# Two rounds of a graph layer in one reading of the matrix: eight load slots for row block 0, two second-round banks, no side blocks

## The diff under test

Row block 0 gets four more load slots, which lie in the space of x1 (not yet written then), so that its sixteen chunks use eight slots; every later load uses the four of before. The side blocks are given up: each row block loads its own chunk 0 in its own phase. Row block 0 has twelve chunks that come again, and four that come again only to be counted, after all else (a phase of their own). The bank of the second-round sums becomes two, used in turn, and ScalarE copies each of them out. The x1 of row block 0 is made ahead of the first visit of phase 1. The early units are in other places, some of twice the size; the low parts of h are made at other visits of phase 0; two rows of the tail change places, and ScalarE makes the fp8 of chunks 9, 11 and 13 of row block 0.

```diff
+MORE_SLOTS = 4
...
-SIDE_ROWS = tuple(range(2, RB - 1))
-FIRST_GROUPS = {0: (2, 3, 4, 5, 6)}
-AGAIN_AT = {9: [(0, 0, "count")], 10: [(0, 1, "count"), (0, 2, "count")],
-            11: [(0, 3, "count"), (0, 14, "count"), (0, 15, "count")],
+SIDE_ROWS = ()
+SIDES_FROM = 3
+FIRST_GROUPS = {0: (1, 2, 3, 4, 5, 6)}
+AGAIN_AT = {11: [(0, 2, "again"), (0, 3, "again")],
             12: [(0, 4, "again"), (0, 5, "again"), (0, 6, "again")],
             13: [(0, 7, "again"), (0, 8, "again"), (0, 9, "again")],
             14: [(0, 10, "again"), (0, 11, "again")], 15: [(0, 12, "again"), (0, 13, "again")]}
-MADE_BY_SCALAR = (9, 10, 11)
-
-EARLY_UNITS = [(2, 5, 0, 0), (2, 11, 0, 1), (2, 14, 1, 1),
-               (3, 11, 0, 2), (3, 14, 1, 2), (4, 3, 2, 2),
-               (4, 11, 0, 3), (4, 14, 1, 3), (5, 3, 2, 3), (5, 6, 3, 3),
-               (5, 11, 1, 4), (5, 14, 2, 4), (6, 3, 3, 4), (6, 6, 4, 4),
-               (6, 11, 1, 5), (6, 14, 2, 5), (7, 3, 3, 5), (7, 6, 4, 5), (7, 9, 5, 5)]
+END_COUNTS = [(0, c, "count") for c in (0, 1, 14, 15)]
+MADE_BY_SCALAR = (9, 11, 13)
+
+EARLY_UNITS = [(2, 10, 0, (0, 1)), (2, 14, 1, (1,)), (3, 11, 1, (2,)), (3, 14, 2, (2,)),
+               (4, 11, 1, (3,)), (4, 14, 2, (3,)), (5, 3, 3, (3,)), (5, 11, 1, (4,)), (5, 14, 2, (4,)),
+               (6, 3, 3, (4,)), (6, 11, 1, (5,)), (6, 14, 2, (5,)), (7, 3, 3, (5,)), (7, 7, 4, (4, 5)),
+               (8, 3, 5, (5,)), (8, 11, 2, (6, 7)), (9, 5, 3, (6, 7)), (10, 5, 4, (6, 7))]
 UNPACK_LEAD = 2
-
-VECTOR_LOW_BEFORE = {12: (3, 4, 5, 6), 15: (7,)}
-
-TAIL_ROWS = (2, 3, 4, 5, 6, 7, 1, 8, 14, 9, 0, 10, 11, 12, 13, 15)
+FIRST_OF_ROW_0 = [u[2] for u in EARLY_UNITS].index(0)
+
+SCALES_AFTER = {1: 1, 3: 2, 5: 3}
+VARIANCES_AFTER = {1: 2, 3: 3}
+LOW_AFTER = {0: (0,), 3: (1, 2), 4: (3,), 6: (4,), 8: (5,), 10: (6,), 13: (7,)}
+
+TAIL_ROWS = (2, 3, 4, 5, 6, 7, 1, 8, 14, 9, 0, 10, 11, 12, 15, 13)
 TAIL_FLAG = 6
 
 
 def x1_places(phase):
 
-    return {"neigh": 0, "z": 1, "bias": 3, "swish": 3, "low": 5} if phase == 1 else \
-        {"neigh": 1, "z": 2, "bias": 5, "swish": 5, "low": 8}
+    if phase in (1, RB):
+        return {"neigh": -1, "z": -1, "bias": 0, "swish": 0, "low": 1}
...
+    if row == RB:
+        return END_COUNTS
...
-VISITS = [Visit(n, at, *v) for n in range(RB) for at, v in enumerate(phase_visits(n))]
+VISITS = [Visit(n, at, *v) for n in range(RB + 1) for at, v in enumerate(phase_visits(n))]
...
-AGAIN_OF = {n: [i for i, v in enumerate(VISITS) if v.row == n and v.kind == "again"] for n in FIRST_GROUPS}
+AGAIN_OF = [i for i, v in enumerate(VISITS) if v.kind == "again"]
+LOAD_SLOT = [i % (SLOTS + MORE_SLOTS) if i < CH else i % SLOTS for i in range(len(VISITS))]
+SLOT_BEFORE = [max((j for j in range(i) if LOAD_SLOT[j] == LOAD_SLOT[i]), default=None) for i in range(len(VISITS))]
+LOADED = [16 * LOAD_SLOT[:i + 1].count(LOAD_SLOT[i]) for i in range(len(VISITS))]
...
-        bank_both = pb("bank_both")
+        bank_both = [pb(f"bank_both{i}") for i in range(2)]
         bank_unit = [pb(f"bank_unit{i}") for i in range(2)]
-        bank_again = [pb(f"bank_again{i}") for i in range(2)]
-        bank_flag = bank_again[1]
+        bank_again = pb("bank_again")
+        bank_flag = bank_again
...
+        more_ring = x1_parts[:, :, :, :].rearrange("p a t u -> p (a t u)").bitcast(f32)
+
+        def loaded(i):
+            s = LOAD_SLOT[i]
+            return ring[:, s, :] if s < SLOTS else more_ring[:, (s - SLOTS) * CHUNK:(s - SLOTS + 1) * CHUNK]
...
-                if i >= SLOTS:
-
-                    sp.wait_ge(vector_took, VECTOR_TOOK[i - SLOTS])
-                    if SCALAR_TOOK[i - SLOTS]:
-                        sp.wait_ge(scalar_took, SCALAR_TOOK[i - SLOTS])
-                sp.dma_start(ring[:, i % SLOTS, :], adj[v.row, v.c]).then_inc(chunk_loaded[i % SLOTS], 16)
+                before = SLOT_BEFORE[i]
+                if before is not None:
+
+                    sp.wait_ge(vector_took, VECTOR_TOOK[before])
+                    if SCALAR_TOOK[before]:
+                        sp.wait_ge(scalar_took, SCALAR_TOOK[before])
+                sp.dma_start(loaded(i), adj[v.row, v.c]).then_inc(chunk_loaded[LOAD_SLOT[i]], 16)
...
+            def copy_x1_sums(row):
+                if row in SIDE_ROWS:
+                    return
+                copy_neigh(row)
+                if row == 1:
+
+                    sc.wait_ge(h_ready, LN_PIECES)
+                if row:
+                    copy_both(row)
...
+                if v.at == 0 and v.phase in (1, RB):
+                    copy_x1_sums(v.phase - 1)
                 if BY_SCALAR[i]:
                     make_f8(i)
+                    if v.c == MADE_BY_SCALAR[-1]:
+
+                        nc.scalar.activation(found[:, 3:4], eps[:, :], ACT.Silu)
...
-                    if v.at in (1, 3, 5):
-                        piece_scales(v.at // 2 + 1)
-                        low_part(v.at // 2)
-                        if v.at < 5:
-                            piece_variances(v.at // 2 + 2)
+                    if v.at in SCALES_AFTER:
+                        piece_scales(SCALES_AFTER[v.at])
+                    if v.at in LOW_AFTER:
+                        for k in LOW_AFTER[v.at]:
+                            low_part(k)
+                    if v.at in VARIANCES_AFTER:
+                        piece_variances(VARIANCES_AFTER[v.at])
+                    continue
+                if v.phase == RB:
...
+                if v.kind == "both" and i == BOTH_OF[v.row][0] and v.row > 2:
+
+                    pe.wait_ge(both_taken, v.row - 2)
...
+            def x1_product(row):
+
+                if row == 0:
+                    pe.wait_ge(w_loaded, 32)
+                else:
+
+                    pe.wait_ge(z_biased, row)
+                pe.wait_ge(neigh_copied, row + 1)
+                z_product(neigh, bank_z)
 
             for i, v in enumerate(VISITS):
+                if v.phase == 1 and v.at == 0:
+                    x1_product(0)
```

More of the change, by code:

```diff
@@ L63 @@
             14: [(0, 10, "again"), (0, 11, "again")], 15: [(0, 12, "again"), (0, 13, "again")]}
-MADE_BY_SCALAR = (9, 10, 11)
-EARLY_UNITS = [(2, 5, 0, 0), (2, 11, 0, 1), (2, 14, 1, 1),
[4 rows of a table removed]
-UNPACK_LEAD = 2
-VECTOR_LOW_BEFORE = {12: (3, 4, 5, 6), 15: (7,)}
-TAIL_ROWS = (2, 3, 4, 5, 6, 7, 1, 8, 14, 9, 0, 10, 11, 12, 13, 15)
+END_COUNTS = [(0, c, "count") for c in (0, 1, 14, 15)]
+MADE_BY_SCALAR = (9, 11, 13)
+EARLY_UNITS = [(2, 10, 0, (0, 1)), (2, 14, 1, (1,)), (3, 11, 1, (2,)), (3, 14, 2, (2,)),
[3 rows of a table added]
+UNPACK_LEAD = 2
+FIRST_OF_ROW_0 = [u[2] for u in EARLY_UNITS].index(0)
[3 more added lines that the diff above has]
+TAIL_ROWS = (2, 3, 4, 5, 6, 7, 1, 8, 14, 9, 0, 10, 11, 12, 15, 13)
 TAIL_FLAG = 6
 def x1_places(phase):
-    return {"neigh": 0, "z": 1, "bias": 3, "swish": 3, "low": 5} if phase == 1 else \
-        {"neigh": 1, "z": 2, "bias": 5, "swish": 5, "low": 8}
+    if phase in (1, RB):
+        return {"neigh": -1, "z": -1, "bias": 0, "swish": 0, "low": 1}
+    return {"neigh": 1, "z": 2, "bias": 5, "swish": 5, "low": 8}
 def kind_of(row, c):
@@ L102, in phase_visits @@
         sides = [(n, 0, "side") for n in SIDE_ROWS]
-        mixed = order[:6]
-        for k in range(max(len(order) - 6, len(sides))):
-            mixed += sides[k:k + 1] + order[6 + k:7 + k]
+        mixed = order[:SIDES_FROM]
+        for k in range(max(len(order) - SIDES_FROM, len(sides))):
+            mixed += sides[k:k + 1] + order[SIDES_FROM + k:SIDES_FROM + 1 + k]
         return mixed + [(1, 0, "both")]
@@ L136 @@
 BOTH_OF = {n: [i for i, v in enumerate(VISITS) if v.row == n and v.kind == "both"] for n in range(RB)}
-AGAIN_OF = {n: [i for i, v in enumerate(VISITS) if v.row == n and v.kind == "again"] for n in FIRST_GROUPS}
+AGAIN_OF = [i for i, v in enumerate(VISITS) if v.kind == "again"]
+LOAD_SLOT = [i % (SLOTS + MORE_SLOTS) if i < CH else i % SLOTS for i in range(len(VISITS))]
+SLOT_BEFORE = [max((j for j in range(i) if LOAD_SLOT[j] == LOAD_SLOT[i]), default=None) for i in range(len(VISITS))]
+LOADED = [16 * LOAD_SLOT[:i + 1].count(LOAD_SLOT[i]) for i in range(len(VISITS))]
 SIDES = [i for i, v in enumerate(VISITS) if v.kind == "side"]
-PHASE_END = {n: max(i for i, v in enumerate(VISITS) if v.phase == n) for n in range(RB)}
 def packed_groups(row):
@@ L171 @@
 EARLY = len(EARLY_UNITS)
-EARLY_PARTS = {(row, c) for _, _, row, c in EARLY_UNITS}
+EARLY_PARTS = {(row, c) for _, _, row, chunks in EARLY_UNITS for c in chunks}
 def tail_groups(row):
@@ L247, in graph_block @@
         bank_z = pb("bank_z")
-        bank_both = pb("bank_both")
+        bank_both = [pb(f"bank_both{i}") for i in range(2)]
         bank_unit = [pb(f"bank_unit{i}") for i in range(2)]
-        bank_again = [pb(f"bank_again{i}") for i in range(2)]
-        bank_flag = bank_again[1]
+        bank_again = pb("bank_again")
+        bank_flag = bank_again
         x_loaded = [sem(f"x_loaded{i}") for i in range(X_LOADS)]
         w_loaded = sem("w_loaded")
```

(76 more changed lines are left out.)

## What the kernel has to compute

```python
def _layernorm(x, axis=-1, eps=1e-05):
    m = jnp.mean(x, axis=axis, keepdims=True)
    v = jnp.var(x, axis=axis, keepdims=True)
    return (x - m) / jnp.sqrt(v + eps)

def reference(x, adj, W, b):              # x: 8192 x 128, adj: 8192 x 8192 of zeros and ones, W: 128 x 128
    h = jnp.maximum(_layernorm(x, axis=-1), 0.0)
    x1 = jax.nn.swish((adj @ h) @ W + b)
    x2 = jax.nn.swish((adj @ x1) @ W + b)
    return x + x2
```

## Baseline

| | before |
|---|---|
| time, median of 3 runs | 993.75 us |
| profiled execution, its own time | 992.3 us |
| span of its profile | 990.4 us |
| TensorE (PE) busy | 924.8 us, 93% |
| VectorE (DVE) busy | 734.2 us, 74% |
| ScalarE (ACT) busy | 630.3 us, 64% |
| DMA, mean over the span | 302 GB/s, 298.78 MB |
| adjacency loads | 272 of 1024 KB |

### Profiler output for the unedited kernel

One profiled execution on the slowest core, in us unless ns is written; L12 is line 12 of the kernel. 1 busy time (PEld: TensorE's weight loads), 2 busy tenths in 40 slices (PEclk: granted clock), 3 DMA queues, 4 the chain that ended last, 5 costly groups with the idle time before them and its releaser, 6 DMA issues.

```text
span 990.4 us, 12446 instructions
## 1 busy us (share of the span) xinstructions
PE 924.8 (93%) x4354; PEld 430.4 (43%) x4354; DVE 734.2 (74%) x1257; ACT 630.3 (64%) x908; POOL 0.2 (0%) x4
## 2 busy tenths in 40 slices
PE   2678998999999999999999999999999899999997
PEld 0233444434444444444444444444444444444554
DVE  7878887999999997888877887868778234333454
ACT  6779999898887878788888887685746000000001
POOL 0000000000000000000000000000000000000000
PEclk9999999999999999999999999999999999999999
DMA  9999999999999998999999998988968200000001
GB/s 359 377 402 384 418 396 373 414 403 391 404 383 369 407 353 366 391 396 414 398 419 397 421 391 331 373 358 297 420 231 326 128 1 22 12 22 12 32 22 55
DMA packets 42545, 298.78 MB, mean 302 GB/s; under 512 B 4720, under 2 KB 4976, under 8 KB 7024
## 3 DMA queue, kind: packets, MB, share of 16 engines
q1 hardware_dynamic: 42480, 297.95, 75.3%
HBM read 293.73 MB, written 4.19 MB: 301 GB/s over the span
## 4 chain that ended last, share of the span: by engine, by line
PE 65%; DMA 13%; DVE 10%; ACT 6%; issue 5%; DVEq 0%; SPq 0%; ACTq 0%
PE bank_first L924 23%; PE bank_unit L961 20%; PE bank_both L931 15%; DMA adj_ring<-adj_dram 13%; ACT signs L463 3%; DVE f_ring L623 2%; DVE f_ring L628 2%; PE bank_unit L951 2%; PE bank_again L931 2%; PE bank_z L896 1%; DVE unpacked L583 1%; PE bank_again L951 1%; PE bank_first L951 1%; DVE acc L730 1%; DVE folded L645 1%
## 5 line engine op out<-in xcount | busy, mean ns | idle before, releaser
L924 PE MATMUL bank_first<-f_ring,h_parts 128*128 128x512 fp8e4 x1944 | 503.1, 382 | 53.9 <-DVE h_parts L611 27.8
L623 DVE SCALAR_TENSOR_TENSOR f_ring<-adj_ring,columns 128x2048 fp8e4<-128x2048 f32 x138 | 314.5, 2288 | 22.2 <-DMA adj_ring<-adj_dram 21.1
L924 PEld LDWEIGHTS bank_first<-f_ring,h_parts 128*128 128x128 f16 x1944 | 188.5, 98 | 291.6 <-DVE h_parts L611 31.5
L455 ACT ACTIVATE signs<-adj_ring 128x2048 uint8<-128x2048 uint32 x138 | 263.4, 1910 | 48.5 <-DMA adj_ring<-adj_dram 46.7
L463 ACT ACTIVATE signs<-adj_ring 128x1024 uint8<-128x1024 uint32 x236 | 264.2, 1124 | 27.4 <-DMA adj_ring<-adj_dram 23.9
L931 PE MATMUL bank_both<-f_ring,x_parts 128*128 128x512 fp8e4 x856 | 255.5, 380 | 0.0
L961 PE MATMUL bank_unit<-unpacked,x_parts 128*128 128x512 fp8e4 x1008 | 223.4, 379 | 2.6 <-DVE unpacked L678 2.6
L628 DVE TENSOR_SCALAR f_ring<-adj_ring 128x2048 fp8e4<-128x2048 f32 x125 | 152.2, 1222 | 43.7 <-DMA adj_ring<-adj_dram 40.6
L961 PEld LDWEIGHTS bank_unit<-unpacked,x_parts 128*128 128x128 f16 x1008 | 98.5, 98 | 118.1 <-issue 2.7
L678 DVE TENSOR_SCALAR unpacked<-packed 128x256 uint32<-128x256 uint32 (+1 forms) x348 | 63.4, 253 | 101.2 <-PE bank_unit L961 101.1
L931 PEld LDWEIGHTS bank_both<-f_ring,x_parts 128*128 128x128 f16 x856 | 83.9, 98 | 101.7 <-issue 1.1
(11 more groups left out here) (65 smaller groups left out, 311.2 us busy)
## 6 DMA issues: line engine op xcount, KB each, us to landing
adj_ring<-adj_dram SPq DMA_DIRECT2D x272, 1024.0 KB, 7.5
acc<-x_dram SPq DMA_DIRECT2D x4, 1024.0 KB, 9.9
adj_ring<-x_dram SPq DMA_DIRECT2D x1, 4096.0 KB, 13.4
out_dram<-adj_ring SPq DMA_DIRECT2D x16, 256.0 KB, 2.0
w_sb<-w_dram SPq DMA_DIRECT2D x1, 64.0 KB, 18.4
b_sb<-b_dram SPq DMA_DIRECT2D x1, 64.0 KB, 20.3
```

The costliest lines, as they stand in the source:

```text
L455: nc.scalar.activation(signs[:, SCALAR_TOOK[i] % 2, :], words, ACT.Sign, accum_out=filled_direct[:, k:k + 1]).then_inc(scalar_took, 1)
L623: nc.vector.scalar_tensor_tensor(out=to, in0=word, scalar=1.0, in1=code.broadcast_to([P, CHUNK]), op0=ALU.is_equal, op1=ALU.mult, saturate ...
L924: last = nc.tensor.matmul(bank_first[v.row % 2][:, :], part[:, v.c * TPC + t, :], adj_tile, start=i == FIRST_OF[v.row] and t == 0 and part ...
```

## Expected

TensorE and the DMA were taken to bound the kernel together, with TensorE at the DMA's pace in phases 1 to 5. The terms 6 - 3 - 8 = -5 us gave 988 us, range 970 to 1006 us.

## On the chip

The edit hardly moved the run time (-0.49%).

The changed kernel takes 989.13 us (median of 20 runs, 986.0 to 993.91) against 994.56 us of the kernel before (20 runs, 989.61 to 997.85). The ratio is 0.9951, with a 95% interval of 0.9937 to 0.9965.

What follows compares the result with a forecast made beforehand.

Steps and rivals of the forecast that it cites:

- the 6 us predicted: Up to about 300 us: without side blocks, loads allow fewer matmuls, so TensorE stands 20 to 35 matmuls back; plus 6 us.
- step on the merge: After 300 us: the 9.6 us of waits for the side blocks' merge go, with some converted-chunk waits; minus 8 us.
- second half: After 300 us: some waits for a converted chunk go, as each load brings more matmuls; within the minus 8 us.
- The 3 us for eight load slots and earlier low parts of h: First 50 us: slower transfer costs 4 us, of which eight slots and earlier low parts bring back about 3.
- the last counts and the new tail order: At the end of the kernel: these changes were claimed to be worth about nothing.
- the sum of minus 5 us: Whole kernel: 6 - 3 - 8 = -5 us, giving 988 us.
- The way to 1004 us: Strongest contrary case: ScalarE, counting every chunk of phases 1 to 3, falls behind the DMA; 15 - 3 - 2 us.
- the 70 counted at the 48th load: Phase 1 shortfall from visit lists: 48 loads allow about 502 first- and second-round matmuls before the change, 432 after.

## Review

### Why the time came out as predicted, and what of the reasons was wrong

**The main cause of the gain is the second bank for the second-round sums**, the accumulator in which a row block's second-round products add up. Added to the old kernel by itself it takes 994.09 us to 986.72 us (ratio 0.9922, interval 0.9897 to 0.9947); without it the changed kernel takes 999.21 us (1.0051), slower than the old kernel. With one bank, the first visit that makes second-round products for a late row block waits until the sums of the row block before have been read out: 9.6 us in six waits before, 8.3 us in six with one bank in the changed kernel, none after 300 us with two. The Trainium skill says in Perfetto Trace Analysis, section Matmuls, that independent matmul groups should rotate through different PSUM banks, so that reading one out overlaps the next group. These traces agree, and the runs put 7 to 10 us on it here.

| ratio to the kernel before | one bank | two banks |
|---|---|---|
| old kernel | 1 | 0.9922 |
| changed kernel (no side blocks) | 1.0051 | 0.9951 |
| changed kernel, side blocks put back | not run | 0.9890 |

**Giving up the side blocks costs 5 to 6 us, about the 6 us predicted.** The side blocks were visits to chunk 0 of row blocks 2 to 14 that lay early, in phase 1, and gave PE 16 matmuls per load. The prediction took 6 us for standing 20 to 35 matmuls behind at 300 us. The changed kernel was 44 behind at 150 us (461 against 505) and 27 at 300 us (1127 against 1154), 5.7 us at the 0.2123 us per matmul of its full stretch (480 us for 2261). With the side blocks alone put back, it took 984.12 us against 989.13 (0.9890 against 0.9951), and had issued 1168 matmuls by 300 us. So the side blocks by themselves are 41 matmuls there, 8.7 us, more than the prediction had; some of that is won back later, and other parts of the change make up for 14 of the 41. The mechanism is the pace of the DMA: without the side blocks PE waits 20.7 us for converted chunks from 60 to 300 us, with them 14.3 us, while the DMA share in the changed kernel is 0.98 to 1.00 from 75 us on.

**The prediction's step on the merge had the right size and the wrong cause.** It booked 8 us because "the waits for the merge of the side blocks, 9.6 us, go". In the trace of the old kernel the line that PE waited for was the merge instruction on VectorE, but that is only the instruction that empties the bank: with no merge and one bank the waits are there, from a ScalarE copy, and with the merge and two banks they are not. Its second half, that later loads bring more matmuls, accounts for less: the old kernel with two banks still loses 4.0 us from 300 to 780 us to waits for converted chunks, the changed kernel none, and with the side blocks put back 2.3 us. Together the stretch brought 54 matmuls, 11.5 us, where 8 were booked.

**The 3 us for eight load slots and earlier low parts of h are not settled.** The transfer does rise, from 377 to 424 GB/s between 25 and 50 us, but it falls to 361 in the next 25 us. With four slots put back in the changed kernel, it took 991.67 us, 2.5 us more by the medians, but 0.9959 (0.9934 to 0.9984) against 0.9951 by the ratios, so that neither 3 us nor nothing is excluded. By 300 us PE had issued the same 1127 matmuls and the DMA had run at the same mean of 397 GB/s, so none of the slots' gain was left there. The earlier low parts weren't tried by themselves. What all parts but the bank and the side blocks bring together lies between two other runs, the old kernel with two banks (986.72 us) and the changed kernel with the side blocks put back (984.12 us): 2.6 us, not clear of the noise (intervals 0.9897 to 0.9947 and 0.9868 to 0.9913), and 15 matmuls by 300 us (1153 against 1168), 3.2 us. That is the booked size, but which part brings it is open; the side blocks also start three visits earlier in the second of these kernels.

**The tail cost about 4 us, not nothing.** The prediction put the last counts and the new tail order at about nothing. The old kernel enters the tail at 780.25 us with 856 second-round matmuls left (its 1008 from packed bits less the 152 of the early units), the new one at 784.89 us with 808 (992 less 184). These 48 matmuls are 10.2 us, yet the tail is only 5.8 us shorter (204.4 us against 210.2). The timelines of PE there, before and after (the last row of each ends with the view):

```profile
780.25 7.07 PE L961 MATMUL bank_unit<-unpacked,x_parts 128*128 128x512 fp8e4 x32
787.15 1.05 PE L896 MATMUL bank_z<-w_sb,neigh 128*128 128x128 f32 x8
790.76 9.44 PE L961 MATMUL bank_unit<-unpacked,x_parts 128*128 128x512 fp8e4 x43 [2.56 <-DVE unpacked L678]
```

```profile
789.64 2.32 PE L982 MATMUL bank_unit<-unpacked,x_parts 128*128 128x512 fp8e4 x10
791.80 1.05 PE L917 MATMUL bank_z<-w_sb,neigh 128*128 128x128 f32 x8
795.76 5.60 PE L982 MATMUL bank_unit<-unpacked,x_parts 128*128 128x512 fp8e4 x18 [2.91 <-DVE x_parts L738]
```

The wait behind the product with W for the last block of x1 (`bank_z`) is about as long as before (2.91 us, for the last block of x1, against 2.56 us for unpacked bits), but after it 18 matmuls take 5.60 us, 0.311 us each, where the old kernel's 43 took 9.44 us, 0.220 each: the granted clock has fallen by the end of the wait, for most of 795 to 799 us to the lower of its two levels (1.2 GHz for 2.4), as the window shows (0.57):

```profile
791.00:795.00 4.00, 1.85 (x13) 1.28 (x11) 0.76 (x2) 1.29 (x3) 0.00 (x0) 1.00 0.00 0
795.00:799.00 4.00, 3.24 (x8) 1.20 (x9) 1.29 (x2) 4.00 (x7) 0.00 (x0) 0.57 0.00 0
799.00:803.00 4.00, 4.00 (x20) 1.84 (x19) 1.16 (x6) 2.53 (x6) 0.00 (x0) 1.00 0.48 131
```

That is 1.6 us (18 times 0.091). PE's waits in the tail are 4.0 us in all, against 2.8 before, another 1.2 us. A further 1.7 us lie at the very end: after PE's last matmul the span goes on for 8.4 us (from 980.9 us to 989.3) where it went on for 6.7 us (from 983.7 to 990.4), with row block 13 in last place of the tail in place of 15. None of these was tried alone, but they go with the tail: all four kernels with the new tail end 8.1 to 9.0 us after PE and lose some 1.5 us to the lower clock near its start, and the two with the old tail end 6.7 us after PE and lose nothing.

So the sum of minus 5 us came out, and in part by luck. By the stages of the two traces, the 5.7 us lost by 300 us stand against 3 booked (6 for the side blocks less 3 for the slots and the low parts), the 11.5 us gained after that against 8, and the 4.4 us lost in the tail against nothing: 1.4 us gained in all, near the 1.1 us between the two spans. The other 4 us between those and the medians lie in how these two executions fell among their runs, and no stage is shown for them. By the runs, one part after another, the terms come near what was booked: the second bank 7.4 us gained (994.09 to 986.72), all other parts but the side blocks 2.6 us gained (to 984.12), the side blocks given up 5.0 us lost (to 989.13). But these sizes hang on the order, as the bank taken out of the changed kernel is worth 10.1 us, and the largest had another cause than the one given. The way to 1004 us that the prediction named, that ScalarE's counting would let the whole shortfall of phase 1 stand, did not come: ScalarE was busy 22.85 to 23.29 us of 25 from 75 to 150 us with the DMA at a share of 1.00, and the shortfall was 44 matmuls at 150 us and 27 at 300 us, not the 70 counted at the 48th load (counted again, the visit lists give 496 against 432 there, 64).

### What to carry to other kernels

A wait names the instruction that released it, not what makes the wait necessary: before crediting the removal of that instruction, ask which buffer it empties and try a second buffer by itself. Here one spare accumulator bank gave at least as much as the whole change (0.9922 against 0.9951 of the old time), and the same change without it was a loss (1.0051). When several parts go in together, measure each with the others kept: the side blocks, given up with the same change, would have been worth 5 to 6 us more.

### What the runs showed of the hardware beyond what was expected

- Reading out one bank took 0.59 us on ScalarE and 0.68 us on VectorE, but with one bank PE stood for up to 1.4 us (ScalarE) or 1.7 us (VectorE) per row block, as the first-round sums (0.60 or 0.69 us) were read out ahead of it on the same engine. The Trainium skill reports in TensorE: Matmul & The Clock Gate, section "HAM oscillation — how this bites in real kernels", a kernel in which double-buffering PSUM gave no further gain. Here a second bank gave 0.8% in one kernel (994.09 to 986.72 us) and 1.0% in the other (999.21 to 989.13 us), so that page's finding is one for its own kernel.
- The granted clock fell behind one gap of PE and not behind another of the same length: after 2.91 us of waiting in the changed kernel 18 matmuls took 0.311 us each, after 2.90 us of waiting at the same place with one bank 32 matmuls took 7.08 us, 0.221 us each. There the clock fell a little later, at the next wait (0.71 from 812 to 816 us), and 64 matmuls then took 15.39 us, 0.240 us each. The changed kernel with four slots goes the first way, the one with the side blocks put back the second; what decides between the two was not looked into. Both lines, from the timeline of PE with one bank in the changed kernel:

```profile
804.46 7.08 PE L982 MATMUL bank_unit<-unpacked,x_parts 128*128 128x512 fp8e4 x32 [2.90 <-DVE x_parts L738]
814.18 15.39 PE L982 MATMUL bank_unit<-unpacked,x_parts 128*128 128x512 fp8e4 x64 [2.65 <-DVE unpacked L699]
```
